# Weight quantization on VectorE by f16 products, blocks laid innermost, and attention in finer pieces

## What was changed

- A weight's steps (the rounded values before the scale) are kept as f16. The block scales of a group of units are split once into a high and a low f16 table (one ACT and three POOL instructions over the small tables). VectorE then forms high half = steps x high table and low half = steps x low table. The f32 product with the scale, the high copy on ACT and the low subtraction on POOL are gone for weights, and stay for y and h.
- In every quantized row the host lays the elements so that the block index is innermost (runs of 32 blocks for gate/up and y, of 8 for down and h), and the weights unit by unit.
- Queries are computed for half of the tokens at a time, scores, their maxima and the exponentials by PSUM bank (12 pieces instead of 4).
- All orders (loads, turns, each engine's list, banks and buffers) are new; loads of wk, wq and wv come before all weight units.

```diff
-SCALED_BY_DVE = {("w", 2), ("w", 5), ("w", 8), ("w", 11), ("w", 14), ("h", 1), ("h", 3)}
+SCALED_BY_DVE = {("h", 1), ("h", 3)}
+STEPS_IN_PSUM = frozenset()
+LOW_BY_POOL = frozenset()
+GATED_BY_POOL = frozenset()
...
-def blocks(ap):
-    return ap.rearrange("p (b k) -> p b k", k=BLK)
-
-
-def per_block(scales):
-    return scales.unsqueeze(2).to_broadcast([P, scales.shape[1], BLK])
+def blocks(ap, run):
+
+    return ap.rearrange("p (g k b) -> p g k b", k=BLK, b=run)
+
+
+def per_block(scales, run):
+    return scales.rearrange("p (g b) -> p g b", b=run).unsqueeze(2) \
+        .to_broadcast([P, scales.shape[1] // run, BLK, run])
 
 
 def block_maxima(nc, dve, u, n):
-    nc.vector.tensor_reduce(u.amax[n], blocks(u.values[n]), AX.X, ALU.max, apply_absolute_value=True) \
-        .then_inc(u.amax_done, 1)
+    run = u.runs[n]
+    nc.vector.tensor_reduce(u.amax[n].rearrange("p (g b) -> p g b", b=run),
+                            u.values[n].rearrange("p (g k b) -> p g b k", k=BLK, b=run),
+                            AX.X, ALU.max, apply_absolute_value=True).then_inc(u.amax_done, 1)
 
 
...
+        w_steps_high, w_steps_low = [sb(f"w_steps_{what}", [P, UNITS * UW // BLK - GU_RUN], F16)
+                                     for what in ("high", "low")]
+        w_split, w_rest = [sb(n, [P, (IC - 4) * UW // BLK]) for n in ("w_split", "w_rest")]
...
+        def steps_of(u):
+            size = w_units.values[u].shape[1]
+            home = squares_of("w", u) if u in STEPS_IN_PSUM else w_units.values[u]
+            return home.bitcast(F16)[:, 0:size]
+
+        def table_of(table, u):
+            return table[:, u * UW // BLK:u * UW // BLK + w_units.values[u].shape[1] // BLK]
...
             load_ctx()
+            load_x(0)
             load_x(1)
-            load_x(0)
             load_wk()
+            load_wq()
+            load_wv()
+            load_u(1)
+            load_u(8)
+            load_u(7)
+            load_u(2)
+            load_u(10)
+            load_u(9)
+            load_u(4)
+            load_bv()
...
-            def w_low(u):
-                low_half(pool, nc.gpsimd, "w", u)
-
...
-            def w_times_scale(u):
-                pool.wait_ge(scales_ready[scale_group(u)], 1)
-                times_scale(nc, pool, w_units, u)
+            def w_tables(k):
+
+                scales, tops, rests = [group_columns(t, k) for t in (w_amax, w_steps_high, w_steps_low)]
+                size = scales.shape[1]
+                if k > 0:
+                    pool.wait_ge(tables_ready[k - 1], 1)
+                pool.wait_ge(split_step[k], 1)
+                nc.gpsimd.tensor_tensor(w_rest[:, 0:size], w_split[:, 0:size], scales, ALU.subtract) \
+                    .then_inc(split_step[k], 1)
+                pool.wait_ge(split_step[k], 2)
+                nc.gpsimd.tensor_tensor(tops, w_split[:, 0:size], w_rest[:, 0:size], ALU.subtract) \
+                    .then_inc(split_step[k], 1)
+                pool.wait_ge(split_step[k], 3)
+                nc.gpsimd.tensor_tensor(rests, scales, tops, ALU.subtract).then_inc(tables_ready[k], 1)
...
-            def queries(g):
+            def queries(f, pair):
+
                 pe.wait_ge(ld_wq, 16)
-                for e in range(TILES):
+                for e in (2 * f, 2 * f + 1):
                     wait_copied(pe, ("x", e))
-                next_bank(("q", g))
-                for c in range(KC):
-                    last = nc.tensor.matmul(bank_of(("q", g))[:, :], wq[:, c, g * P:(g + 1) * P], xT[:, c, :],
-                                            start=(c == 0), stop=(c == KC - 1))
+                next_bank(("q", f, pair))
+                for i in range(2):
+                    g = 2 * pair + i
+                    for c in range(KC):
+                        last = nc.tensor.matmul(bank_of(("q", f, pair))[:, i * 2 * P:(i + 1) * 2 * P],
+                                                wq[:, c, g * P:(g + 1) * P], xT[:, c, f * 2 * P:(f + 1) * 2 * P],
+                                                start=(c == 0), stop=(c == KC - 1))
                 last.then_inc(turned, 1)
 
...
-            def scores(e):
-                if e == 0:
-                    for g in range(GROUPS):
-                        wait_copied(pe, ("q", g))
-                    pe.wait_ge(spread_copied, len(CHUNKS))
-                else:
-                    pe.wait_ge(exp_done, e)
-                for g in range(GROUPS):
-                    for bank, first, heads in SCORE_PARTS[g]:
-                        at = (first % PER_BANK) * CTX
-                        own = (first - g * HG) * CTX
-                        last = nc.tensor.matmul(sc[:, bank, at:at + heads * CTX], qT[:, g, e * P:(e + 1) * P],
-                                                kbd[:, g, own:own + heads * CTX], start=True, stop=True)
+            def scores(e, b):
+                for g, _, _ in SCORE_PARTS[b]:
+                    wait_copied(pe, ("q", e // 2, g // 2))
+                pe.wait_ge(spread_copied, 3 if b == 0 else len(CHUNKS))
+                pe.wait_ge(k_copied, HG)
+                before = [i for i, at in enumerate(SEQUENCE["scores"][0:SEQUENCE["scores"].index((e, b))]) if at[1] == b]
+                if before:
+                    pe.wait_ge(exp_done, nth("exps", *SEQUENCE["scores"][before[-1]]))
+                for g, first, heads in SCORE_PARTS[b]:
+                    at = (first % PER_BANK) * CTX
+                    own = (first - g * HG) * CTX
+                    last = nc.tensor.matmul(sc[:, b, at:at + heads * CTX], qT[:, g, e * P:(e + 1) * P],
+                                            kbd[:, g, own:own + heads * CTX], start=True, stop=True)
                 last.then_inc(s_done, 1)
 
             def turn_probs(e, half, f):
-                pe.wait_ge(exp_done, nth("exps", e))
+                for b in fill_banks(half, f):
+                    pe.wait_ge(exp_done, nth("exps", e, b))
...
-            def exps(e):
+            def exps(e, b):
                 if e >= 2:
-                    wait_turned(act, max((("p", e - 2, half, f) for half in range(2) for f in range(2)),
-                                         key=lambda name: FILL[name][2]))
-                act.wait_ge(smax_done, 2 * e + 2)
-                for h in range(HEADS):
+                    wait_turned(act, max((("p", e - 2, half, f) for half in range(2) for f in range(2)
+                                          if b in fill_banks(half, f)), key=lambda name: FILL[name][2]))
+                act.wait_ge(smax_done, nth("scores_max", e, b))
+                for h in bank_heads(b):
                     at = (h % PER_BANK) * CTX
-                    last = nc.scalar.activation(probs[:, e % 2, h * CTX:(h + 1) * CTX], sc[:, h // PER_BANK, at:at + CTX],
+                    last = nc.scalar.activation(probs[:, e % 2, h * CTX:(h + 1) * CTX], sc[:, b, at:at + CTX],
                                                 ACT.Exp, bias=smax[:, e % 2, h:h + 1], scale=1.0)
...
-            def w_high(u):
-                high_half(act, "w", u)
...
+                scales = group_columns(w_amax, k)
+                nc.scalar.activation(w_split[:, 0:scales.shape[1]], scales, ACT.Copy, scale=SPLIT) \
+                    .then_inc(split_step[k], 1)
...
-                to = squares_of("w", u) if ("w", u) in SCALED_BY_DVE else w_units.values[u]
-                take_steps_away(nc, dve, w_units, u, squares_of("w", u), to)
+                take_steps_away(nc, dve, w_units, u, squares_of("w", u), steps_of(u))
+
+            def w_high(u):
+                slot, before = HALVES["w", u]
+                dve.wait_ge(w_units.rounded, nth("w_rounded", u))
+                dve.wait_ge(tables_ready[scale_group(u)], 1)
+                need(dve, half_turned[slot], 16 * before)
+                run = w_units.runs[u]
+                nc.vector.tensor_tensor(blocks(halves_of("w", u, 0), run), blocks(steps_of(u), run),
+                                        per_block(table_of(w_steps_high, u), run), ALU.mult).then_inc(high["w"], 1)
+
+            def w_low(u):
+                run = w_units.runs[u]
+                nc.vector.tensor_tensor(blocks(halves_of("w", u, 1), run), blocks(steps_of(u), run),
+                                        per_block(table_of(w_steps_low, u), run), ALU.mult).then_inc(low["w"], 1)
 
...
+    def by_block(size):
+        return np.arange(size).reshape(-1, BLK).T.reshape(-1)
+
+    model = by_block(D)
+    inner = (np.arange(IC)[:, None] * P + by_block(P)[None, :]).reshape(-1)
...
```

More of the change, by code:

```diff
@@ new lines @@
+    "h_bound": (0, 2, 3, 4, 1, 5),
+    "h_factors": (0, 2, 3, 4, 1, 5),
+    "h_high": (0, 2, 3, 4, 1, 5),
+    "h_inverse": (0, 2, 3, 4, 1, 5),
+    "h_low": (0, 2, 3, 4, 1, 5),
+    "h_maxima": (0, 2, 3, 4, 1, 5),
+    "h_over_scale": (0, 2, 3, 4, 1, 5),
+    "h_round": (0, 2, 3, 4, 1, 5),
+    "h_rounded": (0, 2, 3, 4, 1, 5),
+    "h_squares": (0, 2, 3, 4, 1, 5),
+    "h_times_scale": (0, 2, 4, 5),
```

(315 more changed lines are left out.)

903 lines of the change are left out of this document (372 added, 531 removed), and 47 rows, old and new, of tables (FILL_ORDER, HALF_ORDER, SILU_ORDER, SQUARE_ORDER).

## What the kernel has to compute

```python
def fp4_quant_dequant(x):                      # BLOCK = 16
    xb = x.reshape(shape[:-1] + (shape[-1] // BLOCK, BLOCK))
    scale = jnp.maximum(jnp.max(jnp.abs(xb), axis=-1, keepdims=True) / 6.0, 1e-12)
    xn = xb / scale
    idx = jnp.searchsorted(_MID, jnp.abs(xn))
    return (_GRID[idx] * jnp.sign(xn) * scale).reshape(shape)

x = x + xattn(layernorm(x), ctx)               # 16 heads of 32, d_model 512
y = layernorm(x)
h = silu(fp4_linear(y, w_gate)) * fp4_linear(y, w_up)      # 512 -> 1408
x = x + fp4_linear(h, w_down)                  # fp4_linear quantizes both factors
```

## Baseline

| | |
|---|---|
| time, median of 3 runs | 204.24 us (203.69 to 204.51) |
| profiled execution, span of the slowest core | 209.1 us |
| spans of the eight cores | 203.6 to 209.1 us |
| TensorE (PE) busy | 181.7 us, 87% |
| VectorE (DVE) busy | 146.1 us, 70% |
| GpSimd (POOL) busy | 141.9 us, 68% |
| ScalarE (ACT) busy | 122.2 us, 58% |
| chain that ended last, by engine | PE 63%, DMA 11%, ACT 9%, POOL 6%, DVE 3% |

### Profiler output for the unedited kernel

One profiled execution on the slowest core, in us unless ns is written; L12 is line 12 of the kernel. 1 busy time (PEld: TensorE's weight loads), 2 busy tenths in 40 slices (PEclk: granted clock), 3 DMA queues, 4 the chain that ended last, 5 costly groups with the idle time before them and its releaser, 6 DMA issues.

```text
span 209.1 us, 2610 instructions; the slowest of 8 cores (203.6 to 209.1 us)
## 1 busy us (share of the span) xinstructions
PE 181.7 (87%) x777; PEld 104.2 (50%) x777; DVE 146.1 (70%) x222; ACT 122.2 (58%) x284; POOL 141.9 (68%) x98
## 2 busy tenths in 40 slices
PE   6329999994595998929899999999999999999991
PEld 6329574432374867619443544355444544444440
DVE  0433589948878889778888999868977988452022
ACT  2022532759999598969485578665955775641000
POOL 1333007968878997849999486999997699845000
PEclk9955799888666799995598889999888998889998
DMA  5999998100007980896455882226659255555214
GB/s 118 290 330 365 331 341 194 52 0 3 0 6 134 290 176 2 187 200 116 94 110 151 200 235 67 53 52 129 121 40 208 56 100 94 110 100 100 50 39 163
DMA packets 54581, 28.27 MB, mean 135 GB/s; under 512 B 50779, under 2 KB 50907, under 8 KB 54056
## 3 DMA queue, kind: packets, MB, share of 16 engines
q1 hardware_dynamic: 54280, 28.11, 56.8%
q10 hardware_dynamic: 288, 0.00, 0.1%
HBM read 14.48 MB, written 1.05 MB: 74 GB/s over the span
## 4 chain that ended last, share of the span: by engine, by line
PE 63%; DMA 11%; ACT 9%; POOL 6%; issue 5%; DVE 3%; SPq 1%; ACTq 0%; DVEq 0%; POOLq 0%
PE tp L892 23%; PE sc L906 11%; PE tp L812 7%; DMA dnT<-in_wkT 6%; PE tp L879 4%; PE tp L906 4%; POOL half L472 4%; PE sc L802 3%; ACT probs L1062 3%; DMA gu<-half 3%; POOL w_raw L280 3%; PE tp L774 3%; DMA xT<-half 2%; PE tp L864 2%; PE sc L848 2%
## 5 line engine op out<-in xcount | busy, mean ns | idle before, releaser
L892 PE MATMUL tp<-gu,xT 128*128 128x512 f16 (+1 forms) x288 | 63.0, 384 | 0.3 <-DMA xT<-half 0.3
L472 POOL TENSOR_TENSOR half<-w_raw,half 128x1024 f16<-128x1024 f32 (+1 forms) x23 | 47.1, 2051 | 13.2 <-ACT half L468 13.2
L257 POOL TENSOR_TENSOR w_raw<-w_raw,w_rec 128x1024 f32<-128x1024 f32 (+1 forms) x17 | 31.8, 1883 | 24.5 <-DVE w_rec L252 24.4
L892 PEld LDWEIGHTS tp<-gu,xT 128*128 128x128 f16 x288 | 29.3, 102 | 33.5 <-issue 17.0
L268 DVE SCALAR_TENSOR_TENSOR w_raw<-sq,w_raw 128x1024 f32<-128x1024 f32 (+1 forms) x23 | 26.8, 1167 | 6.7 <-ACT sq L263 6.6
L468 ACT ACTIVATE half<-w_raw 128x1024 f16<-128x1024 f32 (+1 forms) x23 | 23.6, 1024 | 10.1 <-POOL w_raw L280 5.5
L263 ACT ACTIVATE sq<-w_raw 128x1024 f32<-128x1024 f32 (+1 forms) x23 | 23.1, 1002 | 7.3 <-DVE w_raw L274 4.8
L906 PE MATMUL sc<-dnT,gu 128*128 128x512 f16 x99 | 24.3, 403 | 0.0
L280 POOL TENSOR_TENSOR w_raw<-w_raw,w_amax 128x1024 f32<-128x1024 f32 (+1 forms) x12 | 22.3, 1860 | 0.4 <-DVE w_raw L274 0.3
L227 DVE TENSOR_REDUCE w_amax<-w_raw 128x64 f32<-128x1024 f32 (+1 forms) x17 | 19.5, 1170 | 3.9 <-DMA w_raw<-in_ffn_w 3.9
L274 DVE SCALAR_TENSOR_TENSOR w_raw<-sq,w_raw 128x1024 f32<-128x1024 f32 (+1 forms) x16 | 18.3, 1143 | 0.3
(11 more groups left out here) (110 smaller groups left out, 267.6 us busy)
## 6 DMA issues: line engine op xcount, KB each, us to landing
w_raw<-in_ffn_w SPq DMA_DIRECT2D x16, 512.0 KB, 15.7
x_res<-in_x SPq DMA_DIRECT2D x2, 512.0 KB, 6.9
dnT<-in_wkT SPq DMA_DIRECT2D x1, 1024.0 KB, 11.9
dnT<-in_wvT SPq DMA_DIRECT2D x1, 1024.0 KB, 14.6
gu<-in_wqT SPq DMA_DIRECT2D x1, 1024.0 KB, 16.1
wo<-in_woT SPq DMA_DIRECT2D x1, 1024.0 KB, 7.6
out<-x_res SPq DMA_DIRECT2D x4, 256.0 KB, 2.3
gu<-half SPq DMA_TRANSPOSE x17, 4.5
```

The costliest lines, as they stand in the source:

```text
L257: nc.gpsimd.tensor_tensor(blocks(u.values[n]), blocks(u.values[n]), per_block(u.rec[n]), ALU.mult) \
L472: engine.tensor_tensor(halves_of(kind, n, 1), whole_of(kind, n), halves_of(kind, n, 0), ALU.subtract) \
L892: last = nc.tensor.matmul(bank_of(name)[:, 0:width], yT[:, a, c, t * P:(t + 1) * P], gu[:, units_[0]:units_[-1] + 1, :, w, c * P:(c + 1) * P],
```

## A guess before measuring

Attention was to bound the kernel up to the first gate/up product, then nearly full TensorE, with VectorE a second bound near 193 us. Sum: 204 - 13 (attention) + 2 (given back by VectorE) = 193 us, range 184 to 203.

## Measured

The edit cost 9.3% of the run time.

The changed kernel takes 222.76 us (222.54 to 223.43, 4 runs) against 204.15 us for the kernel before in the same series: a ratio of 1.093 (95% interval 1.090 to 1.096). It is slower by 9%. In some executions the cores of one die run at a lower clock and take longer; ratios here compare executions without that.

The account below looks back on a forecast made before the run.

Parts of the forecast that it names:

- The net load put on VectorE: VectorE's queue: 34 f16 products come to 23 us, five products of 1.22 us go; net +17, busy 146 us becomes 163.
- The price of an f16 product, 0.69 us: VectorE's weight halves: an f16 product handles two elements at a time and costs what 512 f32 elements cost, 0.69 us.
- the forecast's way to a slower kernel: VectorE's f16 products run one element at a time at 1.22 us; VectorE works 180 us, end about 212 us; chance 12%.
- Gate/up starts near 97 us: End of the attention chain: the first gate/up product moves from 110.28 us to near 97 us.
- 13 us from earlier queries and thinner queues: Attention before gate/up: 8 us from earlier query weights and scores after half the queries, 5 us from thinner ACT and POOL queues.
- the part behind this point: From the first gate/up product on: TensorE nearly full, the 94 us to the last product shrink little.
- VectorE becomes a second bound near 193 us: Kernel's end: VectorE runs almost without gaps from 20 to about 187 us, then the last turn and down products follow.
- the 11 us of gain: Whole kernel: the forecast's fall from 204 to 193 us, 13 us gained and 2 us given back by VectorE.

## Looking back

### Why the prediction was wrong

The measured 222.8 us lies 30 us above the forecast 193 us and outside 184 to 203; the direction was wrong too.

The main cause of the slowdown is VectorE's load. Its busy time rose from 146 to 184 us, it was busy 95% of the time from 30 to 200 us (162 of 170 us), and TensorE waited for it: from the first gate/up product to the end TensorE was idle 21 us, where it had been idle 4.5. Two costs, neither of them in the forecast sum, carry most of the miss: block maxima that read with a stride, and f16 products that wait for POOL.

1. **The net load put on VectorE, "+17 us, 163 us in all".** This is the step that failed; the measured value is +38 us. (By the recorded lengths, which overlap a little from one instruction to the next, it is 45 us: 18 for the maxima and 27 for the products less the five that went.) The forecast took the block maxima as unchanged, though the change makes each read 16 elements that lie 32 or 8 apart instead of side by side. A maximum over 1024 elements went from 1.20 to 1.92 us (1.99 us for the hidden values), about 18 us over all 27. With that read pattern alone put back, and everything else changed, the ratio to the kernel before fell from 1.093 to 1.033 (215.1 us, 7.6 us less, on another chip). With the pattern alone put into the kernel before, its maxima took 1.92 us and the ratio was 1.048. The Trainium skill (SBUF — State Buffer, "Door 1: The DMA port swizzle") says that SBUF is read in lines of 16 bytes, four f32, and that an access which goes on to a new line each time pays a penalty; the trace agrees in direction, with 0.7 us per 1024 elements.

2. **The price of an f16 product, 0.69 us.** Right where the product has the way free: the medians were 694 and 681 ns, and with a low table in f32 the low products had a median of 1215 ns. So the forecast's way to a slower kernel, products of 1.22 us, did not happen. Yet the 34 products made 33 us instead of 23, because one that starts while POOL runs an instruction ends only after it (up to 2.57 us; with the product cut to 8 elements one still took 2.04 us). All 11 products longer than 0.9 us ended 0.55 us (one half-size product 0.28 us) after a POOL instruction. With POOL's element work cut away all 1024-element products took 0.69 us on average and the ratio fell from 1.093 to 1.011 (210.4 us, 12 us less, on another chip, with 12 us less on VectorE); part of that is POOL's own shorter instructions, which were not parted from it. The Trainium skill (SBUF — State Buffer, "Who interferes with whom") has the rule: a VectorE instruction with two SBUF inputs contends with a GpSimd instruction that reads SBUF, while one with at most one such input, outside the two-port modes, does not. The trace agrees: the two rounding steps, which read one operand from PSUM, never exceeded 1.24 us beside the same POOL instructions. Two inputs in SBUF are not the only way into the wait: a step on two int32 columns, with one input in SBUF, took 1.74 us instead of 0.17 beside POOL.

3. **"Gate/up starts near 97 us", 13 us from earlier queries and thinner queues.** It started at 109.3 us, within 1 us of before. POOL and ACT did get thinner (by 33 and 10 us), but attention also goes through VectorE's queue: the value bias, whose result TensorE's queue needs before the scores, was added at 37.1 us, some 9.5 us after its product was done, behind maxima of 1.8 to 2.0 us each, and the first scores came at 49.0 instead of 46.5 us. With maxima that read neighbours alone, the bias came at 32.1 and the first scores at 41.5 us. With both costs taken off VectorE gate/up started at 100.5 us, but that kernel also leaves out POOL's element work. So at least a part of the gain was there, and VectorE held it back. The sum also left the part behind this point as it was; it grew from 99.0 to 112.3 us, because TensorE waited there for VectorE and for the transposing DMAs behind it.

4. **"VectorE becomes a second bound near 193 us."** A bound by VectorE was the right mechanism; its size was not, and it did not stay behind attention but held back both stages. With POOL's element work cut and neighbouring maxima, VectorE was busy 156 us and the ratio was 0.966, which of 204.15 us would be about 197 us. That kernel leaves work out, so it is no proof that the rest of the design would be faster. With POOL's work in place, neighbouring maxima and the low products cut, VectorE was busy 162.9 us, the forecast's own 163, and the ratio was 1.011 and not the 0.945 of the forecast. So the load was not the only thing missed: even at that load the 11 us of gain were not there.

What stays open: how the gain of POOL's cut (0.082 by the ratios, 12 us by the times alone) divides between the products' waits and POOL's own shorter work, and why 11 us less on VectorE gave only 4.5 us when the low products were also cut from the kernel with neighbouring maxima. The changed kernel was not run on the chips of the experiments, so the sizes above are less sure than their directions.

### What to carry to other kernels

When a layout is changed to speed up one instruction, price every other instruction that reads the data; here runs of 32 and 8 blocks came with f16 products of 0.68 us (no run tried these products in the old layout) and made 27 reductions 0.4 to 0.8 us slower each. Before work is moved from POOL to an engine that will then be the bound, look at what POOL still runs beside it: here a product with both inputs in SBUF paid for it with up to 2.57 us instead of 0.69, and a rounding step with one input in PSUM did not (at most 1.24 us). An average busy share of 70% is not slack: 17 us more on VectorE cost the kernel before 10 us. And before a forecast leaves a stage as it was, look at who feeds it: TensorE was nearly full behind the first gate/up product, and its idle time there went from 4.5 to 21 us.

### What the runs showed of the hardware

- A reduction over 1024 f32 elements in blocks of 16: 1.20 us with the block's elements side by side, 1.89 us on average with them 32 elements apart, 2.00 us with them 8 apart; 1.88 and 2.01 us in the orders of the kernel before.
- A wait for POOL shows in the profile as a longer VectorE instruction, not as idle time: 2.57 us for an all-f16 product of 0.68 us, 3.10 us for a mixed one of 1.21 us, 2.04 us for one of 8 elements. The two-column step on int32, which reads one tensor from SBUF and takes 0.17 us in the kernel before, took 1.74 us beside a POOL instruction; with neighbouring maxima, on one core, it took 5.93 us and let POOL's back-to-back instructions pass, ending 0.03 us after the last. "Busy" time so hides a wait; the distance between median and longest gives it away.
- The wait goes both ways: POOL instructions that began while a VectorE product was at work took up to 2.80 us, where others of their kind took 2.35 us (the one at 190.45 us is such a case).
- POOL's product with the scale broadcast over the middle dimension instead of the innermost took 2.36 us instead of 1.93 us for 1024 elements, also where no product of VectorE ran beside it. No run changed this alone.
